# Truncation by an OR, half a sign and a rounded write, in the last quantized feed-forward layer

## Time and profile before

| what | us |
|---|---|
| time, median of 3 executions (lowest to highest) | 176.08 (175.94 to 176.58) |
| span of the profiled execution, slowest core (core 2) | 175.8 |
| spans of the 8 cores in it | 171.9 to 175.8 |
| TensorE busy on core 2 | 158.9 (90%) |
| VectorE busy | 124.9 (71%) |
| ScalarE busy | 88.5 (50%) |
| from 166.00 to 168.20: TensorE, VectorE, ScalarE busy | 1.87, 0.88, 0.45 |
| from 168.20 to 175.80: TensorE, VectorE, ScalarE busy | 0.00, 4.25, 1.38 |

### The profile page before, as it was taken

One profiled execution on the slowest core, in us unless ns is written; L12 is line 12 of the kernel. 1 busy time (PEld: TensorE's weight loads), 2 busy tenths in 40 slices (PEclk: granted clock), 3 DMA queues, 4 the chain that ended last, 5 costly groups with the idle time before them and its releaser, 6 DMA issues. The chain is left out here.

```text
span 175.8 us, 2902 instructions; the slowest of 8 cores (171.9 to 175.8 us)
## 1 busy us (share of the span) xinstructions
PE 158.9 (90%) x1029; PEld 139.4 (79%) x1029; DVE 124.9 (71%) x238; ACT 88.5 (50%) x157; POOL 63.4 (36%) x67
## 2 busy tenths in 40 slices
PE   7643999999999999999999999999999999999920
PEld 7542777799999888888888999999799888898820
DVE  0663957785877566358978765577698888999782
ACT  3602536555955735155663455422478875652511
POOL 2007329872334468144734443541230641000001
PEclk9996699999999999999999999999999999999995
DMA  4985898443065600899997545460000000100001
GB/s 144 198 179 213 213 263 242 123 180 111 9 214 178 210 0 0 185 272 234 365 347 223 178 173 179 121 183 0 0 0 2 6 0 5 59 0 0 0 0 60
DMA packets 9518, 22.28 MB, mean 127 GB/s; under 512 B 1568, under 2 KB 1952, under 8 KB 9504
## 3 DMA queue, kind: packets, MB, share of 16 engines
q1 hardware_dynamic: 9360, 22.04, 42.8%
q10 hardware_dynamic: 144, 0.07, 0.1%
HBM read 21.84 MB, written 0.26 MB: 126 GB/s over the span
## 5 line engine op out<-in xcount | busy, mean ns | idle before, releaser
L444 POOL TENSOR_TENSOR wgu_lo<-raw_gu,wgu_hi 128x512 fp32r<-128x512 f32 x18 | 29.4, 1633 | 37.3 <-ACT wgu_hi L550 37.3
L1191 PE MATMUL ring<-xT_hi,wgu_hi 128*128 128x256 f32 (+1 forms) x120 | 35.6, 318 | 0.0
L1192 PE MATMUL ring<-xT_hi,wgu_lo 128*128 128x256 f32 (+1 forms) x120 | 35.6, 318 | 0.0
L438 POOL TENSOR_TENSOR rstd<-mv,minus_half 128x1 f32<-128x1 f32 x19 | 10.8, 569 | 49.0 <-DVE mv L780 49.0
L1191 PEld LDWEIGHTS ring<-xT_hi,wgu_hi 128*128 128x128 f32 x120 | 22.8, 190 | 2.3 <-ACT xT_hi L544 0.4
L1192 PEld LDWEIGHTS ring<-xT_hi,wgu_lo 128*128 128x128 f32 x120 | 22.8, 190 | 1.8
L1195 PE MATMUL ring<-xT_lo,wgu_hi 128*128 128x256 f32 (+1 forms) x120 | 23.6, 318 | 0.0
L579 ACT CAST g_hi<-y 128x256 fp32r<-128x256 f32 (+2 forms) x17 | 8.0, 470 | 30.7 <-DVE y L933 30.6
L550 ACT CAST wgu_hi<-raw_gu 128x1024 fp32r<-128x1024 f32 x20 | 20.8, 1046 | 4.3 <-DMA raw_gu<-ffn_gu_dram 4.3
L843 DVE TENSOR_TENSOR wgu_lo<-raw_gu,wgu_hi 128x512 fp32r<-128x512 f32 x17 | 16.0, 941 | 9.2 <-ACT wgu_hi L550 9.2
L863 DVE TENSOR_TENSOR wd_lo<-raw_d,wd_hi 128x512 fp32r<-128x512 f32 x16 | 21.8, 1369 | 0.0
(11 more groups left out here) (214 smaller groups left out, 346.1 us busy)
## 6 DMA issues: line engine op xcount, KB each, us to landing
raw_gu<-ffn_gu_dram SPq DMA_DIRECT2D x22, 512.0 KB, 4.6
raw_d<-ffn_d_dram SPq DMA_DIRECT2D x22, 256.0 KB, 5.2
x<-x_in_dram SPq DMA_DIRECT2D x4, 256.0 KB, 7.2
raw_gu<-mask_dram SPq DMA_DIRECT2D x4, 256.0 KB, 6.8
raw_gu<-w_mix_dram SPq DMA_DIRECT2D x4, 256.0 KB, 10.8
raw_gu<-w_qkv_dram SPq DMA_DIRECT2D x1, 768.0 KB, 4.4
bo<-b_o_dram SPq DMA_DIRECT2D x1, 256.0 KB, 3.0
raw_gu<-w_o_dram SPq DMA_DIRECT2D x1, 256.0 KB, 4.7
```

Of the source, the lines that this page charges most:

```text
L438: G.tensor_tensor(rstd[:, e:e + 1], mv[:, e, 1:2], minus_half[:], ALU.pow).then_inc(rstd_ready, 1)
L444: G.tensor_tensor(lo[:, 0].rearrange("p k m -> p (k m)"), raw_gu[:, r, 0:KC * P], f32(hi[:, 0].rearrange("p k m -> p (k m)")), ALU.subtrac ...
L1191: nc.tensor.matmul(dst, w[0], m[0], start=start and q == 0, stop=False)
L1192: nc.tensor.matmul(dst, w[late], m[1 - late], start=False, stop=False)
```

```diff
-            def rounded(n, src, c):
+            def make_odd(n, src, c):
                 if n >= 1:
-                    dve.wait_ge(quant_ready, min(n, NGRP))
-                V.tensor_scalar(rnd[:, c], src, -128.0, 127.0, ALU.max, ALU.min).then_inc(rnd_ready, 1)
-
-            def difference(n, src, c):
-                dve.wait_ge(rnd_ready, n + 1)
-                V.tensor_tensor(diff[:, c], rnd[:, c], src, ALU.subtract).then_inc(diff_ready, 1)
-
-            def outward(n, c):
-                dve.wait_ge(diff_ready, n + 1)
+                    dve.wait_ge(whole_ready, min(n, NGRP))
+                V.tensor_scalar(odd[:, c].bitcast(I32), src.bitcast(I32), 1, None, ALU.bitwise_or).then_inc(odd_ready, 1)
+
+            def truncated(n, dst, c):
+                dve.wait_ge(odd_ready, n + 1)
                 dve.wait_ge(sgn_ready, n + 1)
-                V.tensor_tensor(over[:, c], diff[:, c], sgn[:, c], ALU.mult).then_inc(over_ready, 1)
-
-            def step_back(n, c):
-                dve.wait_ge(over_ready, n + 1)
-                V.scalar_tensor_tensor(out=step[:, c], in0=over[:, c], scalar=0.0, in1=sgn[:, c],
-                                       op0=ALU.is_gt, op1=ALU.mult).then_inc(step_ready, 1)
-
-            def truncated(n, dst, c, done):
-                dve.wait_ge(step_ready, n + 1)
-                V.tensor_tensor(dst, rnd[:, c], step[:, c], ALU.subtract).then_inc(done, 1)
+                V.scalar_tensor_tensor(out=dst, in0=sgn[:, c], scalar=-0.5, in1=odd[:, c],
+                                       op0=ALU.mult, op1=ALU.add).then_inc(whole_ready, 1)
...
-                rounded(j, prod1[:, c], c)
-                difference(j, prod1[:, c], c)
-                outward(j, c)
-                step_back(j, c)
-                truncated(j, quant[:, j % 2, c], c, quant_ready)
+                make_odd(j, prod1[:, c], c)
+                if j >= 1:
+                    dve.wait_ge(quant_ready, j)
+                truncated(j, whole[:, c], c)
+                dve.wait_ge(whole_ready, j + 1)
+                V.tensor_scalar(quant[:, j % 2, c], whole[:, c], -128.0, 127.0, ALU.max, ALU.min).then_inc(quant_ready, 1)
...
             for h, c in enumerate(OUT_HALVES):
                 dve.wait_ge(acc_ready, A_FFN1 + h + 1)
-                rounded(NGRP + h, out_bank(h), c)
-                difference(NGRP + h, out_bank(h), c)
-            whole = slice(0, D)
-            dve.wait_ge(diff_ready, NGRP + 2)
-            V.tensor_tensor(over[:], diff[:], rnd[:], ALU.mult).then_inc(over_ready, 1)
-            dve.wait_ge(sgn_ready, NGRP + 2)
-            step_back(NGRP, whole)
-            dve.wait_ge(step_ready, NGRP + 1)
-            dve.wait_ge(quant_transposed, NGRP)
-            V.tensor_tensor(neg_z, step[:], rnd[:], ALU.subtract).then_inc(z_ready, 1)
+                make_odd(NGRP + h, out_bank(h), c)
+            for h, c in enumerate(OUT_HALVES):
+                truncated(NGRP + h, z[:, c], c)
             e = NORM["ffn1", 0]
+            dve.wait_ge(whole_ready, NGRP + 2)
+            norm("ffn1", 0, z[:])
+            dve.wait_ge(aggr_done, e + 1)
+            V.tensor_scalar(y[:, 1], z[:], mv[:, e, 0:1], None, ALU.subtract).then_inc(z_ready, 1)
+            dve.wait_ge(rstd_ready, roots(e))
             dve.wait_ge(z_ready, 1)
-            norm("ffn1", 0, neg_z)
-            dve.wait_ge(rstd_ready, roots(e))
-            dve.wait_ge(z_ready, 2)
             dve.wait_ge(x_shifted, 3)
```

On ScalarE the sign of the output halves is taken from `odd` where it was taken from `rnd`, its waits on `quant_ready` become waits on `whole_ready`, and the centring goes:

```diff
             for h, c in enumerate(OUT_HALVES):
-                act.wait_ge(rnd_ready, NGRP + h + 1)
-                S.activation(sgn[:, c], rnd[:, c], ACT.Sign).then_inc(sgn_ready, 1)
-            e = NORM["ffn1", 0]
-            act.wait_ge(aggr_done, e + 1)
-            S.activation(y[:, 1], neg_z, ACT.Identity, bias=mv[:, e, 0:1], scale=-1.0).then_inc(z_ready, 1)
+                act.wait_ge(odd_ready, NGRP + h + 1)
+                S.activation(sgn[:, c], odd[:, c], ACT.Sign).then_inc(sgn_ready, 1)
```

More of the change, by code:

```diff
@@ L43 @@
 I16 = mybir.dt.int16
+I8 = mybir.dt.int8
 I32 = mybir.dt.int32
@@ L201, in build_two_layers @@
         idle = sb("idle", [P, P], BF16)
[L204 to L207, removed]
+        sgn, whole = (y[:, 3].bitcast(BF16).rearrange("p (a m) -> p a m", a=2)[:, a] for a in range(2))
+        whole = whole.bitcast(I16)
+        odd = prob
+        z = sb("z", [P, D], I8)
         quant = sb("quant", [P, 2, 2 * P], BF16)
-        neg_z = quant[:].rearrange("p a m -> p (a m)")
         quantT = [part[:, 2 * a:2 * a + 2] for part in (pT_hi, pT_lo) for a in range(2)]
@@ L249, in build_two_layers @@
         mixed, oT_hi_ready, oT_lo_ready = sems("mixed oT_hi_ready oT_lo_ready")
-        gu1_ready, silu1_done, prod1_ready, sgn_ready, rnd_ready, diff_ready, over_ready, step_ready, quant_ready = sems(
-            "gu1_ready silu1_done prod1_ready sgn_ready rnd_ready diff_ready over_ready step_ready quant_ready")
+        gu1_ready, silu1_done, prod1_ready, sgn_ready, odd_ready, whole_ready, quant_ready = sems(
+            "gu1_ready silu1_done prod1_ready sgn_ready odd_ready whole_ready quant_ready")
         quant_transposed, quantT_ready, down1_done, u_ready = sems(
@@ L750, in _ @@
                 if j >= 1:
-                    act.wait_ge(quant_ready, j)
+                    act.wait_ge(whole_ready, j)
                 S.activation(sgn[:, 0:n * P], prod1[:, 0:n * P], ACT.Sign).then_inc(sgn_ready, 1)
@@ L760, in _ @@
             transposed_group(NGRP - 1)
-            act.wait_ge(quant_ready, NGRP)
+            act.wait_ge(whole_ready, NGRP)
             for h, c in enumerate(OUT_HALVES):
-                act.wait_ge(rnd_ready, NGRP + h + 1)
-                S.activation(sgn[:, c], rnd[:, c], ACT.Sign).then_inc(sgn_ready, 1)
-            e = NORM["ffn1", 0]
-            act.wait_ge(aggr_done, e + 1)
-            S.activation(y[:, 1], neg_z, ACT.Identity, bias=mv[:, e, 0:1], scale=-1.0).then_inc(z_ready, 1)
+                act.wait_ge(odd_ready, NGRP + h + 1)
+                S.activation(sgn[:, c], odd[:, c], ACT.Sign).then_inc(sgn_ready, 1)
         @block.vector
```

## The result

| | before | after |
|---|---|---|
| time, median (lowest to highest) of 8 executions each, us | 176.01 (175.39 to 177.34) | 173.94 (173.46 to 175.09) |
| ratio, 95% interval | | 0.9882 (0.985 to 0.9915) |
| profiled execution: its own time, span of its slowest core, us | span 175.8 (core 2) | 174.0, span 172.2 (core 6) |
| VectorE busy on that core, us, and its instructions | 124.9, 238 | 119.7, 224 |

The account below looks back on a forecast made before the run. TensorE was taken to bound the groups, with a serial VectorE and ScalarE tail setting the end. 176.08 - 0.35 (gap) - 1.34 (tail) - 0.1 (queueing) = 174.3 us, range 173.6 to 175.1.

Parts of the forecast that it names:

- The bound: Last stage, groups: TensorE works without a gap; VectorE's truncation holds it up only at the last group's transpose, idle 0.32 us.
- that gap: TensorE's wait at the last group's transpose: fewer VectorE operations make its tile ready before TensorE asks, saving about 0.35 us.
- The tail: Serial VectorE and ScalarE chain behind TensorE, second half's first operation to final update: 4.40 us becomes 3.06, saving 1.34.
- What it feared most: Groups and output: 32-bit OR or saturating one-byte write at a quarter rate, about 177.3 us; chance of slower 0.04.
- The centring on VectorE: Output tail: centring moves from ScalarE (final update waiting 0.85 us) to VectorE beside the root, hidden or nearly so.
- no longer queues: Output: the second half no longer waits on VectorE behind the first half's subtraction, saving some 0.1 us more.
- The sum: Whole kernel: savings of 0.35, 1.34 and 0.1 us taken from 176.08 give 174.3 us.

## Why the prediction was right, and where its sum was small

Main cause. The kernel is faster because the truncation of the output, a serial chain behind the last matmul, lost links: from the first VectorE operation on the second output half to the final update 4.40 us before, 3.02 after, so 1.38 of the 1.95 us that the last layer lost on every core. Of these 1.38 us the truncation alone is 1.18, and the centring, moved from ScalarE to VectorE, 0.20. With the new output truncation and centring alone, and the old truncation in the groups, the last layer was 1.46 us shorter and the kernel took 174.76 us; with the new truncation in the groups alone it was 0.41 us shorter and the kernel took 175.68, where 176.0 was the time before.

The bound. The prediction said that TensorE sets the pace in the groups, the six portions of the layer's inner columns, and that VectorE holds it up only at the transpose of the last one. That held. After the change the last tile is ready 1.70 us sooner (20.46 to 18.76 us from the layer's first matmul), and its transpose on TensorE comes 0.49 us sooner, with no wait. With two more clips per group, which nobody reads, that tile came 0.21 us later and the store of the result at the same time.

The size of that gap, TensorE's wait for the last tile, was the one term of the sum that missed clearly: 0.35 us forecast, 0.49 measured. The step that failed was to take the idle time that the profile lists in front of the transpose, 0.32 us, for the gap. That idle time counts from the end of the matmul ahead, and matmuls are pipelined: those ahead of it are listed as 0.28 us long and start 0.12 apart, so that a listed end lies behind the next start. Before the change the matmul ahead of the transpose began here (timeline, core 2):

```profile
165.71 0.28 PE L1452 MATMUL acc<-wd_lo,spare_d 128*128 128x256 f32 x1
```

and the transpose at 166.31, 0.60 later. After the change those two starts are 0.12 apart, as the starts of the matmuls ahead of it are in both kernels. So the gap was 0.60 - 0.12 = 0.48 us, start to start, on this core; the median of the 8 cores gives 0.49.

The tail, from the first VectorE operation on the second output half to the final update, was added up link by link as 3.06 us and measured 3.02. On the core profiled after the change, from start to start: OR to sign 0.45, sign to rounded write 0.52, write to statistics 0.46, statistics to root 1.01, root to final update 0.58. The prediction took the OR and the one-byte write (the output is written as 8-bit integers), of which it had no row, at the price of the clip and the subtraction, 0.42 us; they took 0.42 and 0.43. What it feared most, that the OR or the one-byte write would run at a quarter of the rate and make the kernel slower, didn't come about. The Trainium skill (VectorE: DVE Perf Modes, The perf-mode tier table) gives one-source operations on fp32 data twice the rate from SBUF, and the single rate where an operand lies in PSUM. For the OR on 32-bit integers the trace points the same way, by less than a factor of two: 0.30 us for 256 columns from SBUF in the groups, 0.42 from PSUM, where TensorE's result lies, at the output.

The centring on VectorE was forecast as hidden beside the root on GpSimd. It was: it ends 0.09 us before the root does. With the centring put back on ScalarE the final update came 0.20 us later.

The second output half no longer queues on VectorE behind the first half's subtraction. That was forecast to save 0.1 us and saved 0.08.

The sum: 1.79 us forecast, 1.95 measured within the last layer; of the 0.16 us between them the mis-sized gap is 0.14. Between the medians 2.07 were measured; their interval (1.5 to 2.6 us) holds both 1.79 and 1.95, and no stage that the change touches explains the 0.12 us from 1.95 to 2.07.

## What to carry to other kernels

Where one engine works through a stage without gaps, time freed on another is worth only the waits that it ends, however much busy time goes: here 5.2 us of VectorE, of which the groups' part gave 0.49. Behind the last matmul every link of the chain that ends last counts in full, so a reformulation with fewer dependent operations pays there, and a side operation is best put where it runs beside the one that ends last. To size a wait on TensorE, subtract the usual distance of two starts from the distance that the wait made; to compare variants that differ by tenths of a microsecond, measure stages from a mark inside the layer, which agreed within 0.05 us over cores where the kernel's time spreads by more than 1 us.

## What the runs showed of the hardware

Two VectorE operations with no wait between them start sooner than their durations one after the other would have it: three clips in a row, 0.22 us each, started 0.14 apart, so two spare ones delayed the real one by 0.28 us and not by 0.46. These rows of the kernel before (timeline, core 2) show three further pairs:

```profile
163.42 0.29 DVE L1116 TENSOR_TENSOR prob<-prob,y 128x256 bf16<-128x256 bf16 x1
163.75 0.42 DVE L1120 SCALAR_TENSOR_TENSOR step<-prob,y 128x256 bf16<-128x256 bf16 x1
...
167.97 0.42 DVE L1111 TENSOR_TENSOR prob<-y,acc 128x256 bf16<-128x256 int16 x1
168.31 0.42 DVE L1107 TENSOR_SCALAR y<-acc 128x256 int16<-128x256 f32 x1
...
169.21 0.42 DVE L1160 TENSOR_TENSOR prob<-prob,y 128x512 bf16<-128x512 bf16 x1
169.75 0.69 DVE L1120 SCALAR_TENSOR_TENSOR step<-prob,y 128x512 bf16<-128x512 bf16 x1
```

The clip of the second half follows the difference of the first, on which it doesn't depend, by 0.34 from start to start; the difference of the second half, which needs that clip, follows it by 0.45. The Trainium skill (VectorE: DVE Perf Modes, The DRAIN you can't avoid) tells of eight copies that took the same time with a semaphore after each as with one after the last, and adds that a next operation that isn't held back starts earlier. With the second the trace agrees, by 0.34 against 0.45 us. The first would leave no such difference; here it is about 0.1 us for each operation, and the measurement decides.

In the kernel with the new truncation in the output alone, and in the one with it in the groups alone, the first VectorE operation on the first output half started 1.27 us behind the last transpose, and 1.20 in the others. Their code has the wait for the last quantized tile, long fulfilled, ahead of the wait for TensorE's result; the others have it behind. The rows above have a like case: the step at 169.75 starts 0.12 us after the end of the product that it depends on, with a fulfilled wait for the sign in front of its own, where the step at 163.75, with the one wait, starts 0.04 after it. No run isolates that order, so it remains the likely reason and no more.

What no run here shows is how these writes round, or what they do with numbers beyond the range of their type: that the one-byte write saturates, and so can do without a clip, is an assumption here. With the inputs that the reference draws, the numbers to be truncated in the groups stay below 0.012 in size, so that every quantized tile and the layer's output ahead of its norm are zero. The runs show what the new truncation costs in time, and no more of it.
